# Attention kernel in float32: where TensorE puts the four score products of a slot

## The diff under test

Only the order of TensorE's queue in a slot of a turn with a current pair changes; the other engines' programs stay as they are.

- Before: score 0, score 1, four halves of maxima, score 2, in odd slots the first part of the fill, score 3, in odd slots the second part; in even slots then the weighted values and an END fill. A START fill of an odd slot comes first in that slot.
- After: score 0, four halves of maxima, score 1, in odd slots the first part, score 2, in odd slots the second part; in even slots then the weighted values, the END fill, and the START fill of the odd slot that follows; score 3 last in every slot.

```diff
                 for u in range(SLOTS):
-                    users(turn, u, START)
-                    for j in (0, 1):
-                        if CUR in turn.has:
-                            scores(turn, u, j)
+                    odd = u % 2 == 1
+                    if CUR not in turn.has:
+                        users(turn, u, START)
+                    if CUR in turn.has:
+                        scores(turn, u, 0)
                     for i in range(2):
                         for mh in range(2):
                             max_half(turn, u, i, mh)
                     if CUR in turn.has:
-                        scores(turn, u, 2)
-                    if u % 2 == 1 or CUR not in turn.has:
+                        scores(turn, u, 1)
+                    if odd or CUR not in turn.has:
                         users(turn, u, END, 0)
                     if CUR in turn.has:
-                        scores(turn, u, 3)
-                    if u % 2 == 1 or CUR not in turn.has:
+                        scores(turn, u, 2)
+                    if odd or CUR not in turn.has:
                         users(turn, u, END, 1)
-                    if u % 2 == 0:
+                    if not odd:
                         for b in (u - 2, u - 1):
                             if u > 0 and CUR in turn.has:
                                 weighted(p, turn.parity, b)
...
                         if CUR in turn.has:
                             users(turn, u, END)
+
+                            users(turn, u + 1, START)
+                    if CUR in turn.has:
+                        scores(turn, u, 3)
```

## The program it belongs to

```python
xa = x.reshape(b, c, S, ah, S, aw).transpose(0, 2, 4, 3, 5, 1).reshape(b, A, L, c)   # b=8, A=4, L=1024, c=256
qkv = jnp.einsum('balc,adc->bald', xa, W_in) + b_in[None, :, None, :]
q, k, v = jnp.split(qkv, 3, axis=-1)
...
scores = jnp.einsum('balhd,bamhd->bahlm', q * scale, k)
attn = jax.nn.softmax(scores, axis=-1)
o = jnp.einsum('bahlm,bamhd->balhd', attn, v).reshape(b, A, L, c)
o = jnp.einsum('balc,adc->bald', o, W_out) + b_out[None, :, None, :]
y = o + xa
mu = jnp.mean(y, axis=-1, keepdims=True)
var = jnp.mean((y - mu) ** 2, axis=-1, keepdims=True)
y = (y - mu) * jax.lax.rsqrt(var + EPS) * gamma + beta
```

## The kernel as it stood

| | |
|---|---|
| median of 3 runs | 4461.77 us (4457.82 to 4470.08) |
| the profiled execution | 4458.99 us, span 4457.2 us |
| mean granted TensorE clock | 0.975 |
| PE (TensorE matmul) busy | 4258.7 us, 96%, 23200 matmul records |
| POOL (GpSimd) busy | 3664.0 us, 82% |
| DVE (VectorE) busy | 3225.0 us, 72% |
| ACT (ScalarE) busy | 2697.5 us, 61% |
| scores, L648 | 4096 matmuls 128x512, mean 455 ns of one |
| exponentials, L494 | 4096, mean 599 ns of one |
| maximum reductions, L614 | 2048, mean 1214 ns of one |
| halves of maxima, L663 | 4096 matmuls, mean 401 ns of one |
| weighted values, L676 | 8192 matmul records, mean 611 ns of one |

### Its profile

How to read it: one execution, slowest core, us unless ns; L and a number is a source line. 1 busy time by engine, 2 the same in 40 slices (tenths; PEclk the granted TensorE clock), 3 DMA queues, 4 the chain that set the end, 5 groups by cost and what they waited for, 6 DMA issues and landing times.

```text
span 4457.2 us, 78105 instructions
## 1 busy us (share of the span) xinstructions
PE 4258.7 (96%) x23200; PEld 2380.6 (53%) x23200; DVE 3225.0 (72%) x3334; ACT 2697.5 (61%) x4837; POOL 3664.0 (82%) x1608
## 2 busy tenths in 40 slices
PE   6999999999999999999999999999999999999996
PEld 4555555555555555555555555555555555555552
DVE  5777777777777777677777767777777776777773
ACT  3666665666656666566665656666566565666663
POOL 2888888888878878787888888888888887888885
PEclk7999999999999999999999999999999999999997
DMA  5234233333233242233332332323433323324221
GB/s 159 66 79 96 48 87 87 78 85 89 64 92 91 68 96 58 73 95 80 95 83 55 91 92 68 96 52 84 101 74 91 70 65 91 89 69 96 54 72 38
DMA packets 173345, 358.29 MB, mean 80 GB/s; under 512 B 32992, under 2 KB 72032, under 8 KB 172896
## 3 DMA queue, kind: packets, MB, share of 16 engines
q1 hardware_dynamic: 172896, 352.58, 32.7%
HBM read 77.21 MB, written 38.27 MB: 26 GB/s over the span
## 4 chain that ended last, share of the span: by engine, by line
PE 75%; issue 9%; DVE 7%; DMA 4%; SPq 3%; ACT 1%; DVEq 0%; POOL 0%; ACTq 0%; POOLq 0%
PE ps_s L648 22%; PE ps_m L663 18%; PE ps_o L676 13%; PE ps_x L739 7%; PE ps_x L720 5%; PE ps_x L748 4%; DMA q_stack<-max_lo 3%; DVE row_neg L614 3%; PE ps_x L698 3%; PE ps_x L704 2%; DVE parts L531 2%; PE ps_x L728 1%; SPq L291 1%; DVE y L540 1%; SPq L290 1%
## 5 line engine op out<-in xcount | busy, mean ns | idle before, releaser
L494 ACT ACTIVATE probs<-ps_s 128x512 f32<-128x512 f32 x4096 | 2282.2, 599 | 1253.2 <-PE ps_s L648 1221.1
L614 DVE TENSOR_REDUCE row_neg<-ps_m 128x1 f32<-128x1024 f32 x2048 | 2426.1, 1214 | 814.2 <-PE ps_m L663 809.6
L416 POOL TENSOR_TENSOR sums<-sums,probs 128x1024 f32<-128x1024 f32 x1280 | 3004.5, 2388 | 0.0
L648 PE MATMUL ps_s<-q_stack,k_stack 98*128 98x512 f32 x4096 | 1655.6, 455 | 71.3 <-issue 50.0
L416 POOL TENSOR_TENSOR sums<-probs 128x1024 f32<-128x1024 f32 x256 | 607.5, 2394 | 751.7 <-ACT probs L494 751.7
L648 PEld LDWEIGHTS ps_s<-q_stack,k_stack 98*128 98x128 f32 x4096 | 733.5, 189 | 835.3 <-ACT probs L494 426.0
L663 PE MATMUL ps_m<-k_stack,q_stack 96*128 96x512 f32 x4096 | 1145.1, 401 | 23.0 <-DVE row_neg L614 22.9
L676 PE MATMUL ps_o<-probs,v 128*32 128x512 f32 x8192 | 1009.7, 611 | 15.1 <-ACT probs L494 11.0
L663 PEld LDWEIGHTS ps_m<-k_stack,q_stack 96*128 96x128 f32 x4096 | 774.1, 192 | 215.4 <-DVE row_neg L614 53.5
L676 PEld LDWEIGHTS ps_o<-probs,v 128*32 128x32 f32 x8192 | 219.5, 110 | 462.1 <-issue 415.3
L720 PE MATMUL ps_x<-attn,wo 128*128 128x512 f32 x512 | 265.1, 599 | 3.5 <-DVE attn L566 2.7
(11 more groups left out here) (86 smaller groups left out, 2058.6 us busy)
## 6 DMA issues: line engine op xcount, KB each, us to landing
q_stack<-parts SPq DMA_DIRECT2D x256, 256.0 KB, 4.1
k_stack<-parts SPq DMA_DIRECT2D x256, 256.0 KB, 4.4
scratch<-in_x SPq DMA_DIRECT2D x32, 1024.0 KB, 8.5
q_stack<-parts SPq DMA_DIRECT2D x256, 128.0 KB, 4.4
k_stack<-parts SPq DMA_DIRECT2D x256, 128.0 KB, 4.0
y<-in_x SPq DMA_DIRECT2D x32, 1024.0 KB, 4.9
scratch<-stat_q SPq DMA_DIRECT2D x256, 128.0 KB, 2.7
out_y<-y SPq DMA_DIRECT2D x32, 1024.0 KB, 10.4
```

The costliest lines, as they stand in the source:

```text
L416: pool.tensor_tensor(acc, first, probs[:, u % PRING, cols], ALU.add).then_inc(summed, 1)
L494: act.activation(probs[:, u % PRING, j * HALF:(j + 1) * HALF], ps_s[:, j % 2, :], ACT.Exp, scale=SCALE).then_inc(exp_done, 1)
L614: dve.tensor_reduce(row_neg[:, step % 2, c:c + 1], ps_m[:, c % 2, :], mybir.AxisListType.X, ALU.max, negate=True).then_inc(chunk_maxed, 1)
L648: pe.matmul(ps_s[:, j % 2, :], k_stack[0:ROWS, s // 2, j, t * P:(t + 1) * P], q_stack[0:ROWS, s // 2, s % 2, j, :], start=True, stop=True) ...
```

## Expected

TensorE was taken to set the time, losing short waits for the exponentials. Gains of 2.2 us plus about 0.2 us a turn, 2.4 x 32 turns = 77 us, gave 4385 us, with a range of 4325 to 4445 us.

## Timing with the edit

The kernel now needs 3.7% more time.

The changed kernel takes 4626.95 us (median of 4 runs, 4621.07 to 4628.13), the kernel before 4459.80 us beside it (4454.40 to 4470.08). The ratio is 1.0369 with a 95% interval of 1.0348 to 1.0390: 167 us slower, where 77 us faster was forecast.

A forecast was written before the change was run, and what follows sets the result against it.

The forecast's parts named there:

- a tie: Slot pairs followed by row sums, or maxrow behind a qk projection: VectorE sets the pace, no gain; 5 of 16 pairs.
- its longer operations: ScalarE's longer operations delay score 2 in places; about 0.2 us a turn added to the gain.
- The strongest way to be slower: Maxima copy behind exponential 3, then max_lo, delay eight START fills 0.5 us each: about 4513 us; slower by over 0.3%: 0.08.
- 0.27 us of wait removed: Even slots, scores before the weighted values: score 3's wait for exponential 1, behind exponential 0, goes; 0.27 us.
- about 0.2 us kept a pair of slots: Gain left per pair of slots after closer scores across the border take some back: about 0.2 us.
- The wait of score 2 behind score 1: Score 2 comes right behind score 1 in the new order; expected to give 0.05 to 0.15 us back.
- 11 of 16 pairs gain: Slot pairs other than the 5 ties gain; together 2.2 us a turn.
- 2.4 us a turn in all: Whole gain a turn: 2.2 us from 11 pairs plus about 0.2 us for score 2's delays; 77 us over 32 turns.

## Looking back

### Why the prediction was wrong

**The main cause.** The new order puts score 3 of slot 0 behind the weighted values and the row sums, and ScalarE's in-order program has two copies of 1.0 us behind that score's exponential, which make `x_hi`, the high part of the next pair's input. They start 4.61 us after the weighted values instead of 0.60 us; `x_lo` on VectorE and the read-out of the row sums queue behind them. TensorE stands still for 3.43 us ahead of the v projection, once in each of the 30 turns that have both a pair behind and a pair ahead, and then runs that projection at a mean granted clock of 0.54 instead of 1.00. Slot 1 takes 8.56 us instead of 3.30; these 5.25 us are as much as the whole difference of 5.07 us a turn between the kernels. With the copies alone moved ahead of that exponential, and TensorE's new order untouched, the kernel takes 4454.69 us against 4457.09 us before, ratio 0.9999 (0.9985 to 1.0012). With only score 3 of slot 0 moved in the old kernel it takes 4589.07 us, 132 us more.

**The step that failed: the pair of slots 0 and 1 was counted as a tie.** The prediction started from TensorE, which sets the time and loses short waits for the exponentials; that holds in most slots. It then took every pair of slots with row sums behind it for a tie, at no cost, from what the timeline shows in one such pair. Slots 0 and 1 are such a pair, and they are where the time went. In the sum ScalarE ran exponentials, and its longer operations stood only on the side of the gain, with 0.2 us a turn; of what stands behind exponential 3 the prediction weighed the copy of the maxima, and the two `x_hi` copies had no term at all. Delaying one score by the 3.6 us of weighted values and row sums (2043.23 to 2046.80 in the trace) delayed these copies and all that follows them on VectorE: 5.25 us a turn where the sum had nothing.

**The strongest way to be slower: a similar mechanism, but the wrong operation and the wrong size.** It was the copy of the maxima behind exponential 3, with 0.5 us at each of eight START fills, 128 us gross. Of the four slots with the transposed maxima behind them, 4, 12 and 28 came out level (0.00 us) and 20 gained. The wait of `max_lo` for that copy did grow, from 108.9 to 195.6 us over the span, but it is as long in the kernel with early `x_hi` copies, which takes no more time than the kernel before. The harm was in one place a turn, with two copies of 1.0 us in place of one of 0.27 us: 3.59 us of its 5.25 are the later start of the v projection, and 1.66 the lower clock (3.81 us instead of 2.15). The prediction had no term for the clock either.

**0.27 us of wait removed, about 0.2 us kept a pair of slots: a little too much.** The two scores ahead of the weighted values take 0.57 us instead of 0.73, and the slots without a START fill that gained shrank by 0.13 to 0.16 us. The wait of score 2 behind score 1, forecast at 0.05 to 0.15 us, is 0.11 (0.57 less two matmuls of 0.23).

**11 of 16 pairs gain: wrong count.** Six did so (slots 6, 14, 20, 22, 26 and 30). Slots 4 and 28, also counted as gains, were level: there the transposition of the maxima now waits 0.28 us a turn for VectorE's last reduction, where its matmul did not wait before. Slots 10 and 18 lost 0.48 and 0.47 us, and slot 2 gained nothing. For row sums the tie held to the hundredth up to their start, 3.74 us after the first half of maxima in slots 8, 16 and 24 of both kernels. But slot 16 lost 0.61 us behind that point, and in slots 0 and 1 there was no tie.

**2.4 us a turn in all: the amount came by other slots.** The gains are there, 2.7 us a turn, which is luck as far as the sum goes: 0.88 in the six slots, and 0.79, 0.51 and 0.48 in slots 0, 23 and 31, which had no term. (In slot 23 it is mostly a wait of TensorE's scores for a DMA into `q_stack`, 11.4 us in 16 times over the span before and 0.2 us in one after.) Slots 9, 10, 16, 17 and 18 give 2.26 back, and the first and the last turns lose the rest, so the order is worth nothing even with slot 1 mended. Of the give-back 0.9 us is shown to be ScalarE's second square and second scale-and-shift, which score 2 now waits for: with the early `x_hi` copies and both of these moved by one place, slots 10 and 18 lost 0.46 us each and the time fell from 4454.69 to 4436.07 us, 0.43% under the kernel before. Slot 9's 0.25 us is gone when score 3 stands ahead of the START fill in all even slots. For slots 16 and 17, 1.06 us, the longer waits for GpSimd's sums are a reading of the trace, which no run tested; their cause stays open.

### What to carry to other kernels

An operation that is moved later in one queue moves everything that stands behind its consumer in the other engines' queues. Before moving it, list for each engine what comes after the operation that waits for it, how long that takes, and who needs it next; the engine's busy share (ScalarE's was 61%) did not show it here. When a reorder meant to save tenths of a microsecond costs percents, a slot-by-slot table of starts from both traces finds the place at once, and the remedy may be two operations on another engine and not a return to the old order.

### What the runs showed that was not expected

The stall costs more than its length: after a wait of 3.43 us, TensorE's granted clock stood at 0.56 in the window of 3 us that holds its end and at 0.50 in the next, so the twelve projection matmuls and the scores between them and behind them took 4.0 us (2052.13 to 2056.13) where they take 2.15 us at a clock of 1.00. It was so in all 30 turns with this stall. A stall of 1.39 us at the same place, in the kernel with score 3 ahead of the START fill, was followed by a lower clock in 5 of 30 turns only. In the other 25 the projection took 2.23 to 2.25 us, so a shorter stall saved more than its own length.

Putting score 3 ahead of the START fill made the five START slots faster than in either of the two orders compared, by 0.17 to 0.24 us each, so the tie in these slots was made by score 3 standing behind the fill.
